# Merged FFN heads, a last butterfly level on TensorE, exponentials one step later, and sums of squares on GpSimd in a twelve-sublayer decoder

**Trace summary.** One profiled execution on the slowest core, in us unless ns is written; L12 is line 12 of the kernel. 1 busy time (PEld: TensorE's weight loads), 2 busy tenths in 40 slices (PEclk: granted clock), 3 DMA queues, 4 the chain that ended last, 5 costly groups with the idle time before them and its releaser, 6 DMA issues. The chain is left out here.

```text
span 3696.4 us, 55018 instructions
## 1 busy us (share of the span) xinstructions
PE 3011.3 (81%) x16870; PEld 2203.5 (60%) x16888; DVE 2610.3 (71%) x8154; ACT 1861.4 (50%) x5724; POOL 469.7 (13%) x589
## 2 busy tenths in 40 slices
PE   7985564988999999775599855699999999998565
PEld 5653332756777778552277632377777777776354
DVE  4658887348888887668855589667667676775776
ACT  4546675115555555446522234466666666664232
POOL 0002111001111110221111100111111111111100
PEclk9996555989999999886699977799999999998577
DMA  1004555100000000101100131000000000000011
GB/s 61 2 9 91 102 105 119 56 15 1 1 1 1 1 1 1 43 33 20 43 1 1 48 117 29 23 1 1 1 1 1 1 1 1 1 1 36 3 23 43
DMA packets 192417, 96.23 MB, mean 26 GB/s; under 512 B 186112, under 2 KB 190336, under 8 KB 190464
## 3 DMA queue, kind: packets, MB, share of 16 engines
q1 hardware_dynamic: 192128, 92.73, 10.3%
HBM read 44.47 MB, written 2.10 MB: 13 GB/s over the span
## 5 line engine op out<-in xcount | busy, mean ns | idle before, releaser
L2269 ACT ACTIVATE L3A_probs<-L3A_masked,L3A_negmax 128x128 f32<-128x128 f32 (+1 forms) x512 | 229.3, 451 | 222.0 <-DVE L3A_negmax L2320 221.2
L336 PE MATMUL ps<-s_weights_b,s_XT 128*128 128x512 f32 (+1 forms) x640 | 300.7, 600 | 17.0 <-ACT s_XT L759 7.1
L2320 DVE CUSTOM_DVE_ANT_0 L3A_masked<-ps,L3A_hidden,L3A_negrstd 128x128 f32<-128x128 f32 (+1 forms) x512 | 193.7, 415 | 104.1 <-PE ps L2211 80.7
L2239 PE MATMUL ps<-s_weights_b,L3A_OT 128*128 128x256 f32 x1024 | 263.2, 380 | 0.0
L2192 POOL TENSOR_TENSOR L3A_rstd<-L3A_ve,s_mhalf 128x4 f32<-128x4 f32 x144 | 145.1, 1007 | 866.2 <-DVE L3A_ve L2152 866.2
L2176 DVE TENSOR_TENSOR L3A_rot<-ps,L3A_G 128x512 f32<-128x512 f32 x144 | 99.6, 692 | 207.4 <-ACT s_oT L2117 128.4
L885 ACT ACTIVATE L0X_pf<-ps,L0X_bias,L0X_qscale 128x512 int16<-128x512 f32 x256 | 197.0, 777 | 94.0 <-DVE L0X_bias L918 93.5
L336 PE MATMUL ps<-s_weights_b,s_Xc 128*128 128x512 f32 x512 | 241.3, 594 | 0.0
L915 DVE TENSOR_REDUCE L0X_negmax<-ps 128x2 f32<-128x1024 f32 x128 | 156.1, 1220 | 38.8 <-PE ps L826 38.5
L336 PEld LDWEIGHTS ps<-s_weights_b,s_XT 128*128 128x128 f32 x640 | 122.8, 211 | 101.5 <-issue 71.6
L2239 PEld LDWEIGHTS ps<-s_weights_b,L3A_OT 128*128 128x128 f32 x1024 | 175.4, 191 | 13.1
(11 more groups left out here) (510 smaller groups left out, 8298.8 us busy)
## 6 DMA issues: line engine op xcount, KB each, us to landing
s_weights_b<-w_L3A SPq DMA_DIRECT2D x1, 9984.0 KB, 26.8
s_weights_b<-w_L1A SPq DMA_DIRECT2D x1, 7936.0 KB, 21.5
s_weights_a<-w_L2F SPq DMA_DIRECT2D x1, 4224.0 KB, 12.8
s_weights_b<-w_L1F SPq DMA_DIRECT2D x1, 3840.0 KB, 12.1
s_weights_b<-w_L3F SPq DMA_DIRECT2D x1, 3136.0 KB, 11.3
s_weights_a<-w_L2A SPq DMA_DIRECT2D x1, 2898.0 KB, 10.5
s_weights_a<-w_L0F SPq DMA_DIRECT2D x1, 2176.0 KB, 9.8
s_X<-x SPq DMA_DIRECT2D x1, 2048.0 KB, 8.3
```

The lines of the kernel that those rows point to most:

```text
L336: last = pe.matmul(out, lhs(k), rhs(k), start=(k == 0), stop=(k == n - 1))
L2239: last = pe.matmul(c.bank(3)[:, j * DM:(j + 1) * DM], OT[:, u % 4, j * P:(j + 1) * P], w["wo"][:, h, :], start=(h == 0 and j == 0), stop=( ...
L2269: last = a.activation(pr[:, u % 4, cols], ms[:, u % 2, cols], ACT.Exp, bias=nmx[:, h, j:j + 1], scale=-1.0, accum_out=sm[:, h, j:j + 1])
L2320: last = eng.tensor_tensor_reduce(out=ms[:, u % 2, cols], in0=s[:, cols], in1=hidden[:, P - j * P:2 * P], scale=-1.0 if gated else nrs[:, ...
```

**Old kernel.**

| | us |
|---|---|
| time before, median of 3 (3693.35 to 3704.68) | 3699.54 |
| the profiled execution, its time | 3698.16 |
| the profiled execution, its span | 3696.4 |
| PE busy (81%) | 3011.3 |
| DVE busy (71%) | 2610.3 |
| ACT busy (50%) | 1861.4 |
| POOL busy (13%) | 469.7 |
| mean granted TensorE clock | 0.874 |

**Reference program.**

```python
# L1F, L2F, L3F: FFN with quantized activations and ternary weights (256 -> 1024 -> 256)
# L2F:  s = clip(mean(|w|), 1e-5);  wq = clip(round(w / s), -1, 1) * s
# L1F:  s = mean(|w|);  wq = round(tanh(w / (s + 1e-8))) * arctanh(s)
h = silu(xq @ w1q.T) * (xq @ w2q.T)      # xq: int8-like rounding of x per token
# L3F only: h = hadamard(h) over the 1024 hidden columns, before h is rounded
y = quant(h) @ w3q.T
# L1A (16 heads) and L3A (32 heads), 4 key/value heads, width 128:
p = softmax(causal(rope(norm(q)) @ rope(norm(k)).T));  o = p @ v;  y = o @ wo
# L2A: linear attention with decay, then an RMS norm over its 256 outputs
out = o * rsqrt(mean(o * o, -1) + 1e-5) * w;  y = out @ Wo
```

**Change tried.** The head block of the three FFNs is merged into the main block: ScalarE makes two of the three sums, and the weights are made in steps 0 to 2, between the work of the first tiles. In L3F VectorE does two of three butterfly levels; the third is done by TensorE, which multiplies each half by `[H, H]` or `[H, -H]`, 256 columns wide, and adds the halves in PSUM. In L1A and L3A ScalarE's exponentials and VectorE's normalization come one step later, and the input turn moves by a step. In L2A GpSimd adds the four chunks of squares, and TensorE sums rows with one matmul for each token tile.

```diff
# FFN, TensorE
+                    if g == 0:
+                        pe.wait_ge(w_ready, 2)
...
                     for ch in range(FCH):
                         last = pe.transpose(c.bank(5 + ch // 4)[:, (ch % 4) * P:(ch % 4 + 1) * P],
-                                            hb[:, t % 2, ch * P:(ch + 1) * P], c.k["ident"])
+                                            h[:, t % HB, ch * P:(ch + 1) * P], c.k["ident"])
...
                     pe.wait_ge(uT_ready, t + 1)
-                    for ch in range(FCH):
-                        last = pe.matmul(c.bank(5 + ch // 4)[:, (ch % 4) * P:(ch % 4 + 1) * P], uT[:, ch, :], w["h128"],
-                                         start=True, stop=True)
+                    for ch in range(FCH // 2):
+                        two = c.bank(5 + ch // 2)[:, (ch % 2) * 2 * P:(ch % 2 + 1) * 2 * P]
+                        pe.matmul(two, uT[:, ch, :], hx[:, 0:2 * P], start=True, stop=False)
+                        last = pe.matmul(two, uT[:, ch + FCH // 2, :], hx[:, P:3 * P], start=False, stop=True)
                     last.then_inc(had_made, 1)
...
# FFN, ScalarE
+                    q_ = hq[:, t % 2, :]
+                    if hadamard:
+                        q_ = q_.rearrange("p (two g x) -> p g two x", two=2, x=P)
+                        x = x.rearrange("p (g two x) -> p g two x", two=2, x=P)
+                    a.activation(q_, x, ACT.Copy, scale=rq[:, t, 2:3]).then_inc(hround_ready, 1)
+
+                def prepare(m):
+                    a.wait_ge(inv_ready, 1)
+                    if norms:
+                        a.activation(parts[m], parts[m], ACT.Tanh, scale=inv[:, m:m + 1]).then_inc(part_ready, 1)
+                    elif m == 1:
+                        a.activation(parts[1], parts[1], ACT.Identity, bias=c.magic[:, 0:1], scale=inv[:, 1:2]).then_inc(part_ready, 1)
+                    elif m == 2:
+                        a.activation(parts[2], parts[2], ACT.Identity, bias=c.magic[:, 0:1], scale=inv[:, 2:3]).then_inc(part_ready, 1)
+                        a.wait_ge(part_ready, 2)
+                        a.activation(flat(Wb[2][:]), parts[2], ACT.Identity, bias=nmagic[:, 0:1]).then_inc(part_ready, 1)
...
+                for m in (2, 1):
+                    a.activation(flat(Wb[2][:]), parts[m], ACT.Abs, accum_out=tot[:, m:m + 1]).then_inc(last_sums_ready, 1)
+                    a.wait_ge(last_sums_ready, 3 - m)
...
# FFN, VectorE
-                    for s in (1, 2, 4):
+                    for s in (1, 2):
                         a_, b_ = (y.rearrange("p (g two x) -> p g two x", two=2, x=s * P) for y in (src, dst))
...
+                    if s == 0:
+                        weights(1)
+                    if s == 2:
+                        weights(2)
# grouped attention, ScalarE
                     if 0 <= s - 5 < U and not gated:
                         take_out(s - 5)
+                    if 0 <= s - 1 < U:
+                        exps(s - 1)
                     for x in early.get(s, []):
                         act_side(a, x)
                     if 0 <= s - 3 < U:
                         take_probs(s - 3)
-                    if 0 <= s < U:
-                        exps(s)
# grouped attention, VectorE
+                    if 0 <= s - 2 < U:
+                        normalize(s - 2)
                     if 0 <= s < U:
                         maxima(s)
-                    if 0 <= s - 1 < U:
-                        normalize(s - 1)
# L2A
-            last = project(pe, c.bank(0)[:, j * DM:(j + 1) * DM], lambda k: OT[:, k, j * P:(j + 1) * P],
-                           lambda k: w["wo"][:, k, :], PCH)
-            if j == TT - 1:
-                for u in range(TT):
-                    last = project(pe, c.bank(6)[:, u:u + 1], lambda k: sq[:, k, u * P:(u + 1) * P],
-                                   lambda k: c.ones[:, 0:1], PCH)
-                last.then_inc(S.y_made, 1)
+            project(pe, c.bank(0)[:, j * DM:(j + 1) * DM], lambda k: OT[:, k, j * P:(j + 1) * P], lambda k: w["wo"][:, k, :], PCH)
+
+        def pe_squares(pe, t=0):
+
+            pe.wait_ge(sq_added, t + 1)
+            for u in range(TT):
+                last = pe.matmul(c.bank(6)[:, u:u + 1], sqs[:, u * P:(u + 1) * P], c.ones[:, 0:1], start=True, stop=True)
+            last.then_inc(S.y_made, 1)
+
+        def pool_squares(g, t, ready):
+
+            g.wait_ge(o_ready, ready)
+            if t:
+                g.wait_ge(S.y_made, t)
+            g.tensor_tensor(sq[:, 0:2, :], sq[:, 0:2, :], sq[:, 2:4, :], ALU.add).then_inc(sq_half, 1)
+            g.wait_ge(sq_half, t + 1)
+            g.tensor_tensor(sqs[:], sq[:, 0, :], sq[:, 1, :], ALU.add).then_inc(sq_added, 1)
...
                     if r == 4:
+                        pe_squares(pe, b)
                         pe_v(pe, b)
...
+                    a.wait_ge(sq_added, m // 2 + 1)
                     a.copy(OT[:, two, :].rearrange("p c t -> p (c t)"), bank)
                     a.activation(sq[:, two, :].rearrange("p c t -> p (c t)"), bank, ACT.Square).then_inc(o_ready, 1)
```

More of the change, by code:

```diff
@@ L1249, in sublayer_ternary_ffn @@
         if hadamard:
-            hb = S.sb("hb", [P, 2, F1024])
+            hb = S.sb("hb", [P, F1024])
+            hx = S.sb("hx", [P, 3 * P])
             uT = S.sb("uT", [P, FCH, P])
-        (tanh_ready, ln_ready, xi_ready, xi_turned, xiT_ready, xsum_ready, xmean_ready, xrr_ready,
-         gu_made, pre_ready, silu_ready, gu_used, hsum_ready, hmean_ready, hrr_ready, u_ready, u_turned, uT_ready, had_made,
+        (sums_ready, sums_made, inv_ready, part_ready, w_ready, xi_ready, xi_turned, xiT_ready, gu_made, silu_ready, gu_used,
@@ L1254, in sublayer_ternary_ffn @@
          hscale_ready, hround_ready, hiT_ready, y_tile, xscale_ready, xround_ready) = S.sem(
[L1255 to L1258, removed]
+            "sums_ready", "sums_made", "inv_ready", "part_ready", "w_ready", "xi_ready", "xi_turned", "xiT_ready", "gu_made",
@@ new lines, in sublayer_ternary_ffn @@
+            "silu_ready", "gu_used", "hscale_ready", "hround_ready", "hiT_ready", "y_tile", "xscale_ready", "xround_ready")
+        last_sums_ready, = S.sem("last_sums_ready")
+        if norms:
+            ln_ready, xsum_ready, xmean_ready, xrr_ready, hsum_ready, hmean_ready, hrr_ready = S.sem(
+                "ln_ready", "xsum_ready", "xmean_ready", "xrr_ready", "hsum_ready", "hmean_ready", "hrr_ready")
+        if biases:
+            pre_ready, = S.sem("pre_ready")
+        if hadamard:
+            u_ready, u_turned, uT_ready, had_made = S.sem("u_ready", "u_turned", "uT_ready", "had_made")
@@ L1259, in sublayer_ternary_ffn @@
         hq_turned = S.sem("hq_turned_0", "hq_turned_1")
         parts = [flat(w["w1"]), flat(w["w2"]), flat(w["w3"])]
[L1261 to L1301, removed]
@@ L1302, in sublayer_ternary_ffn @@
-        S.clear()
+        warm = S.sb("warm", [P, 1])
+        nmagic = S.sb("nmagic", [P, 1])
+        count = 1.0 / (F1024 * DM)
         def row(t):
@@ L1310, in _ @@
             def _(sp):
+                prefetch(sp)
                 for t in range(NT):
@@ L1364, in down @@
                         pe.wait_ge(S.var_ready, t)
+                    else:
+                        pe.wait_ge(w_ready, 3)
                     project(pe, c.bank(7)[:, 0:DM], lambda k: hiT[:, t % 2, k * P:(k + 1) * P],
                             lambda k: Wb[2][:, k, :], FCH).then_inc(y_tile, 1)
+                pe.wait_ge(sums_ready, 1)
+                pe.wait_ge(last_sums_ready, 2)
+                pe.matmul(c.bank(0)[:, 0:3], c.ones[:], tot[:, 0:3], start=True, stop=True).then_inc(sums_made, 1)
                 for s in range(NT + LAG):
@@ L1416, in round_hidden @@
                         a.wait_ge(hq_turned[t % 2], 16 * (t // 2))
-                    a.activation(hq[:, t % 2, :], x, ACT.Copy, scale=rq[:, t, 2:3]).then_inc(hround_ready, 1)
+                    q_ = hq[:, t % 2, :]
+                    if hadamard:
+                        q_ = q_.rearrange("p (two g x) -> p g two x", two=2, x=P)
[3 more added lines that the diff above has]
+                    a.wait_ge(inv_ready, 1)
+                    if norms:
+                        a.activation(parts[m], parts[m], ACT.Tanh, scale=inv[:, m:m + 1]).then_inc(part_ready, 1)
[5 more added lines that the diff above has]
+                        a.activation(flat(Wb[2][:]), parts[2], ACT.Identity, bias=nmagic[:, 0:1]).then_inc(part_ready, 1)
                 if norms:
                     square_input(0)
+                a.wait_ge(S.loaded, 16)
+                for m in (2, 1):
+                    a.activation(flat(Wb[2][:]), parts[m], ACT.Abs, accum_out=tot[:, m:m + 1]).then_inc(last_sums_ready, 1)
+                    a.wait_ge(last_sums_ready, 3 - m)
+                if norms:
+                    a.wait_ge(inv_ready, 1)
+                    a.activation(lnp[:, 0:3], mean[:, 0:3], ACT.Ln, bias=c.ones[:, 0:1]).then_inc(ln_ready, 1)
```

(71 more changed lines are left out.)

**Estimate beforehand.** Each change was taken to act in a stage with its own limit, L3A bound by TensorE; +30 - 18 - 24 - 8 = -20 us gave 3680 us, range 3648 to 3706.

**After the run.**

| | before | after |
|---|---|---|
| median, us | 3698.67 | 3638.79 (3636.36 to 3640.61) |
| span of the profiled execution, us | 3696.4 | 3636.0 |
| PE busy, us | 3011.3 | 3011.7 |
| DVE busy, us | 2610.3 | 2576.2 |
| mean granted TensorE clock | 0.874 | 0.88 |

The account below looks back on a forecast made before the run.

Parts of the forecast that it names:

- The step that failed: L3A: of TensorE's idle time, 26.7 us stand behind ScalarE's copy of the output, held up by waiting exponentials; 20 us taken.
- The 4 us for L1A: L1A: the later exponentials were taken to win 4 us, beside 20 us in L3A.
- The forecast wait: The wait behind ScalarE's copy of the output, which the waiting exponentials hold up; read in L3A as 26.7 us.
- L3F: L3F: doubled transform columns inside the loop that sets the tile's period add 1.9 us for 16 tiles, +30 us.
- That the clock may rise within the transform: L3F: 3.48 us more a tile at that row's clock, about half if it rises once TensorE has been kept busy.
- The FFN heads: 14.4 us from the matmul of the sums to the first gate matmul; 6 us taken in each of three FFNs, -18 us.
- L2A: L2A: 144 weight loads become 36, 13 us of 17.5; GpSimd's sums and the later variance give some back: -8 us.
- the term for the exponentials: Later exponentials win 20 us in L3A, at most 39 there, and 4 us in L1A: -24 us.

**Why the prediction was too cautious.**

Forecast were 3680 us, 20 less than before; measured were 3638.8 us, 60 less.

**The main cause of the 60 us is that in L3A ScalarE's exponential no longer holds up the copy of the output that TensorE waits for: 39 us.** Putting exponentials and normalization back at their old step cost 46.6 us (3685.4 against 3638.8), 39.3 of them in L3A. The later exponentials alone, with the normalization at its old step, gave L3A's whole gain (961.7 us against 964.5). The mechanism was the forecast one. In the kernel before, ScalarE waited 221.2 us in L3A for the maxima of the same step, and the copy of the output that TensorE's next values matmul needs stood behind that wait; TensorE waited 26.7 us for this copy, after the change not at all. With the exponentials at their old step and the normalization a step later, ahead of the maxima, ScalarE waited 346.7 us and L3A took 1073.7 us. The place of the exponential within its step made no difference (3639.1 us).

**The step that failed: of TensorE's 39 us of idle time in L3A the prediction put 26.7 us behind ScalarE's copy of the output, and took 20 us of them as won.** The term was mis-sized; it measured 39.3 us in L3A. With exponentials and normalization put back, TensorE idled 33.1 us of 1003.8 (1003.80 less 970.74), in the changed kernel 3.6 us, so 29.5 us of idle time went. The other 9.8 us came out of TensorE's busy time, 970.74 to 960.91 us for the same matmuls. So a part of the waiting is booked as busy, under the end of the matmul ahead. The starts, which don't depend on where a matmul is said to end, show the whole: from the matmul ahead to each values matmul 169.6 us passed in sum with the old order and 130.2 in the changed kernel, 39.4 us less. The prediction held that L3A could win 39 us at most, its idle time; with the moved turn (below) it won 45.6. Idle time of the weight loads ahead of the values matmul also priced the waits better than TensorE's idle time: 105.4 us with the old order, 71.8 after, a difference of 33.6; with the normalization alone late 175.5, a difference of 103.7 for 109.2 us of L3A. The Trainium skill, "TensorE: Matmul & The Clock Gate", section "Step-by-step: what each phase is for", says that the drain of one matmul overlaps the fill of the next and that an isolated one can't hide it. This case's trace agrees as far as it goes: the values matmul took 390 ns on average with the stalls and 380 without, but the profile models the ends of matmuls.

**The 4 us for L1A, also from the exponentials:** with exponentials and normalization put back, L1A lost 5.4 us. The forecast wait wasn't its cause, since the values matmul of L1A stood idle for only 0.2 us in the kernel before; which wait was, stays open.

**A part that the prediction didn't price: the turn of the sublayer's input, moved by one step in L1A and L3A.** Putting it back alone cost 13.9 us (3652.7 against 3638.8), 6.7 of them in L3A and 5.8 in L1A. In L3A it takes away stalls of TensorE on rotated rows (7.6 us with the turn put back, 2.2 without). The description of the change names it, and the forecast left it at nothing without a reason.

**L3F, where the third butterfly level moved from VectorE to a transform twice as wide on TensorE: right in sign and mechanism, too dear.** The forecast was that the transform stands in the loop that sets the tile's period and VectorE's third level doesn't: +30 us. With that level back on VectorE and the narrow transform the kernel took 3619.1 us, 19.7 less, which is 1.2 us a tile instead of 1.9. The 16 transforms kept TensorE busy for 81.6 us with the doubled columns and for 57.0 before, 1.5 us more a tile. Doubling did not double them, chiefly because the wide ones were granted more of the clock (at the full clock a narrow one took 2.05 us and a wide one 3.72): 0.62 to 0.72 for most and 1.00, that is 2.4 GHz, for three, where 15 of the narrow ones were granted 0.50 to 0.57, near 1.2 GHz. That the clock may rise within the transform was part of the forecast.

**The FFN heads: right in size as read from the traces.** The time from the matmul of the sums to the first gate activation fell by 16.7 us in three heads, where 18 were taken; no run undid them.

**L2A: mis-sized.** 13.8 us against 8. The row of weight loads fell from 17.5 to 4.8 us, which is the 13 us that the prediction had worked out; the 5 us that it took off for GpSimd's sums and the later variance didn't show. The granted clock of the stretch was 0.93 before and 0.94 after; no run undid this part alone.

So the sum failed by errors the same way: the term for the exponentials was about half of what it measured (24 us against 46.6), the moved turn went unpriced (13.9), the loss in L3F was taken 10 us too large, and the gain in L2A 6 too small. Together the measured parts come to 71 us, more than the 60 of the whole kernel: parts that are undone one at a time overlap (in L1A 5.4 and 5.8 us, against 9.2 won), and the rest of the span grew by 7.5 us, 2.5 of them in a sublayer that wasn't changed.

**What to carry to other kernels.**

In a queue that runs in order, look for the instruction at its head that waits for work of the same step while copies stand behind it that the bounding engine needs; taking it up one step later gave 39 us of 1004 here, and which place it has within the step gave nothing. Don't take the busy time of a nearly saturated TensorE for the least that its work needs: here the same matmuls were booked with 971 us when they stalled and with 961 when they didn't. Before work is moved from a busy engine to TensorE, see which of the two stands in the loop: here VectorE's busy time fell by 20 us, and the kernel took 20 us more.

**What the runs showed of the hardware.**

TensorE's busy time for the same 4,980 or so matmul records of L3A at a granted clock of 1.00 was 958.9 us with 2.8 us of idle time between them and 982.3 us with 91. In L3F a transform that was granted the full clock throughout took 2.05 us with 128 columns and 3.72 with 256; over all 16 tiles the sum rose from 57.0 to 81.6 us, since the narrow ones were granted 0.50 to 0.57 of the full clock but for one, and the wide ones 0.62 or more.
